# Post-mix scaling on POOL and every fourth raw-score copy on VectorE, in rows of 600 keys and more

## The edit

From group 74 on (604 keys and more, 54 of 128 groups in each batch) the instruction that scales `mix_post` into `post` (128x64, float32) leaves VectorE's list and stands at the head of POOL's step s, for the group s - 5. Of the copies of raw scores to `stage`, those with `p % 4 == 2`, in the second round of a unit with two rounds, move from ACT to VectorE: that is the last unit's pairs 2 and 6, 2 copies of 128x514 in a batch and 4 in all.

```diff
--- before.py
+++ after.py
@@ -889,6 +889,11 @@
 
                 SHORT = 600
 
+                LONG = 600
+
+                def staged_by_vector(u, p, r):
+                    return rounds[u] == 2 and r == 1 and p % 4 == 2
+
                 def qk_count(u, p):
 
                     return 1 if u == 0 else 1 + sum(rounds[1:u]) * PAIRS + rounds[u] * (p + 1)
@@ -1082,6 +1087,14 @@
                         g.tensor_scalar(cell(negmax, t), rowmax[:, t % SMALL, 0:1], rowmax[:, t % SMALL, n - 1:n], -1.0,
                                         ALU.max, ALU.mult).then_inc(max_ready, 1)
 
+                    def scale_post(t):
+
+
+                        pool.wait_ge(rtotal_ready, t + 1)
+                        pool.wait_ge(at_ready, at_count(t - 2))
+                        g.tensor_scalar(post[:, t % 2, :], mix_post[:, :], cell(rtotal, t), None,
+                                        ALU.mult).then_inc(post_ready, 1)
+
                     def check_key(t):
 
 
@@ -1089,6 +1102,8 @@
                         g.tensor_scalar(cell(hit, t), cell(key, t), 0.0, None, ALU.is_gt).then_inc(hit_ready, 1)
 
                     for s in range(T + 5):
+                        if 0 <= s - 5 < T and reach(s - 5) >= LONG:
+                            scale_post(s - 5)
                         if FIRST <= s - 1 < T:
                             second_threshold(s - 1)
                         if FIRST <= s < T:
@@ -1167,6 +1182,13 @@
                         return v.tensor_scalar(out.bitcast(U32), x.bitcast(U32), ALL_BUT_SIGN,
                                                cell(side, t).bitcast(U32), ALU.bitwise_xor, ALU.bitwise_xor)
 
+                    def stage_second(u, p):
+                        dve.wait_ge(qk_ready, qk_count(u, p))
+                        dve.wait_ge(qk_staged, qk_count(u, p) - 1)
+                        n = half[u]
+                        v.tensor_copy(stage[:, p % 2, 2 * n:4 * n].rearrange("p (k n) -> p k n", k=2),
+                                      qk_ps[:, :, 0:n]).then_inc(qk_staged, 1)
+
                     def again_if_missed(t, kt):
 
 
@@ -1197,6 +1219,8 @@
                         v.reciprocal(cell(rtotal, t), cell(total, t)).then_inc(rtotal_ready, 1)
 
                     def scale_post(t):
+                        if reach(t) >= LONG:
+                            return
                         dve.wait_ge(rtotal_ready, t + 1)
                         if t >= 2:
                             dve.wait_ge(at_ready, at_count(t - 2))
@@ -1257,6 +1281,9 @@
                             scale_post(old)
                         if s + 1 < T:
                             copy_mixed(s + 1, TAIL)
+                        u, p = pair_of(s)
+                        if u < UNITS and staged_by_vector(u, p, 1):
+                            stage_second(u, p)
                         if 0 <= kt < FIRST:
                             dve.wait_ge(mix_copied, mix_count(kt))
                             wd = reach(kt)
@@ -1308,6 +1335,9 @@
                             act.wait_ge(written[p % 2], 32 * (4 * (u - 1) + rounds[u] * (p // 2)))
                         n = half[u]
                         for r in range(rounds[u])[part]:
+                            if staged_by_vector(u, p, r):
+                                staged[0] += 1
+                                continue
                             act.wait_ge(qk_ready, staged[0] + 1)
                             a.activation(stage[:, p % 2, 2 * n * r:2 * n * (r + 1)].rearrange("p (k n) -> p k n", k=2),
                                          qk_ps[:, :, 0:n], ACT.Copy).then_inc(qk_staged, 1)

```

## The program it belongs to

```python
q = l2norm(q)
k = l2norm(k)
dots = jnp.einsum('bhid,bhjd->bhij', q, k) * QK_SCALE
dots = jnp.einsum('hg,bgij->bhij', W_pre_th, dots)
dots = jnp.where(causal[None, None], mask_value, dots)
top = jax.lax.top_k(dots, TOPK)[0]
vk = top[..., -1:]
dots = jnp.where(dots < vk, mask_value, dots)
attn = jax.nn.softmax(dots, axis=-1)
attn = jnp.einsum('hg,bgij->bhij', W_post_th, attn)
out = jnp.einsum('bhij,bhjd->bhid', attn, v)
```

## Baseline

| | |
|---|---|
| median of 3 runs | 1761.42 us |
| lowest to highest | 1761.05 to 1763.28 us |
| the profiled execution's own time | 1771.65 us |
| its span | 1770.0 us |
| busy: DVE / PE / ACT / POOL | 78% / 69% / 68% / 48% of the span |
| mean granted TensorE clock | 0.811 of full speed |

### Profiler output for the unedited kernel

How to read it: one execution, slowest core, us unless ns; L and a number is a source line. 1 busy time by engine, 2 the same in 40 slices (tenths; PEclk the granted TensorE clock), 3 DMA queues, 4 the chain that set the end, 5 groups by cost and what they waited for, 6 DMA issues and landing times. The chain is left out here.

```text
span 1770.0 us, 59571 instructions
## 1 busy us (share of the span) xinstructions
PE 1219.5 (69%) x21809; PEld 835.2 (47%) x21809; DVE 1372.7 (78%) x4597; ACT 1198.1 (68%) x2753; POOL 855.9 (48%) x2255
## 2 busy tenths in 40 slices
PE   2589357777787778666636874677767777777565
PEld 1444246555555555446424432565545454445453
DVE  6756167889999999984856652678899999999846
ACT  1256257788899999874223552667889999998722
POOL 1000167777776766551100002777777777665510
PEclk9699555789889999877667995566898999998866
DMA  3041334466667676510030513345556677674100
GB/s 106 5 156 41 56 80 102 115 142 147 157 155 177 176 178 156 128 44 21 0 99 26 158 25 61 87 99 130 140 142 167 167 173 174 165 173 98 23 20 24
DMA packets 248552, 189.95 MB, mean 107 GB/s; under 512 B 119712, under 2 KB 244320, under 8 KB 248176
## 3 DMA queue, kind: packets, MB, share of 16 engines
q1 hardware_dynamic: 248176, 185.43, 42.9%
HBM read 95.14 MB, written 90.21 MB: 105 GB/s over the span
## 5 line engine op out<-in xcount | busy, mean ns | idle before, releaser
L1044 POOL TENSOR_SCALAR a_first<-a_z_tab,a_sigma,a_mv 128x2 f32<-128x2 f32 x240 | 221.1, 921 | 141.4 <-DVE a_sigma L1246 141.0
L1460 PE MATMUL a_at_ps<-a_post,a_probs 64*64 64x64 f32 x10176 | 254.8, 252 | 25.0 <-ACT a_attnT L1359 22.4
L1412 PE MATMUL a_qk_ps<-kT,qT 64*64 64x257 f32 (+14 forms) x2048 | 207.3, 482 | 53.0 <-ACT a_stage L1312 35.5
L1429 PE MATMUL a_mix_ps<-a_regrouped,mix_pre 64*64 64x4 f32 (+62 forms) x2064 | 197.7, 458 | 46.7 <-DMA a_regrouped<-score_scratch 30.0
L1460 PEld LDWEIGHTS a_at_ps<-a_post,a_probs 64*64 64x64 f32 x10176 | 212.8, 160 | 32.4 <-ACT a_attnT L1359 21.4
L1445 PE MATMUL a_o_ps<-a_ones,a_hit 128*1 128x1 f32 x480 | 45.2, 163 | 253.9 <-issue 168.5
L1312 ACT ACTIVATE a_stage<-a_qk_ps 128x514 f32<-128x514 f32 (+14 forms) x256 | 156.5, 612 | 91.5 <-DMA score_scratch<-a_stage 57.9
L1335 ACT ACTIVATE a_unused<-a_mixed,a_negt 128x76 bf16<-128x76 f32 (+29 forms) x240 | 180.5, 752 | 51.0 <-POOL a_negt L1055 47.3
L1124 DVE TENSOR_SCALAR_CACHE_REDUCE a_mixed<-a_mix_ps 128x20 f32<-128x20 f32 (+51 forms) x256 | 179.0, 699 | 35.8 <-PE a_mix_ps L1433 34.7
L1359 ACT ACTIVATE a_attnT<-a_at_ps 128x1024 f32<-128x1024 f32 (+7 forms) x256 | 174.6, 682 | 39.9 <-PE a_at_ps L1460 38.2
L1191 DVE SCALAR_TENSOR_TENSOR a_probs<-a_shifted,a_kth,a_probs 128x76 f32<-128x76 f32 (+29 forms) x240 | 188.4, 785 | 4.5 <-ACT a_hits L1348 4.1
(11 more groups left out here) (172 smaller groups left out, 2570.6 us busy)
## 6 DMA issues: line engine op xcount, KB each, us to landing
score_scratch<-a_stage SPq DMA_DIRECT2D x64, 128.5 KB, 2.6
gate_scratch<-p_gates SPq DMA_DIRECT2D x16, 512.0 KB, 2.6
q_scratch<-p_q_out SPq DMA_DIRECT2D x32, 256.0 KB, 3.5
a_gate_u<-gate_scratch SPq DMA_DIRECT2D x32, 256.0 KB, 3.8
score_scratch<-a_stage SPq DMA_DIRECT2D x32, 241.0 KB, 3.6
qT<-q_scratch SPq DMA_DIRECT2D x60, 128.0 KB, 2.7
score_scratch<-a_stage SPq DMA_DIRECT2D x32, 225.0 KB, 3.2
score_scratch<-a_stage SPq DMA_DIRECT2D x32, 209.0 KB, 3.3
```

Source lines behind the costliest of these rows:

```text
L1044: g.tensor_scalar(first[:, k, :], z_tab[:, t, :], cell(sigma, t), mv[:, k, 0:1], ALU.mult, ALU.subtract).then_inc(threshold[0], 1)
L1412: ins = te.matmul(qk_ps[64 * c:64 * c + 64, k, 0:n], qT[64 * k:64 * k + 64, p, :], kT[64 * k:64 * k + 64, p, a0:a0 + n], start=True, stop= ...
L1429: ins = te.matmul(mix_ps[64 * b:64 * b + 64, c, 0:n], mix_pre[half_rows, :], slot(t)[half_rows, b, n1 * r:n1 * r + n], start=True, stop=no ...
L1460: ins = te.matmul(at_ps[64 * k:64 * k + 64, b, 64 * j:64 * j + 64], probs[half_rows, t % PROBS, a0 + 64 * k:a0 + 64 * k + 64], post[half_r ...
```

## On the chip

The kernel now needs 0.9% more time.

| | before | after |
|---|---|---|
| median | 1761.15 us (20 runs) | 1777.26 us (20 runs) |
| lowest to highest | 1756.63 to 1776.83 us | 1770.14 to 1786.89 us |
| ratio of the times | | 1.009, 95% interval 1.0075 to 1.0104 |
| span of the profiled execution | 1770.0 us | 1780.0 us |
| busy: DVE / PE / ACT / POOL | 78 / 69 / 68 / 48% | 76 / 69 / 67 / 51% |

The account below looks back on a forecast made before the run. VectorE was taken to bound the rows of many keys, ACT close behind. ACT's cap of 0.17 us a step less 0.05 for lateness, taken as 0.13 us x 108 = 14 us, gave 1747 us, 8 times in 10 between 1736 and 1764.

Parts of the forecast that it names:

- What bounds the kernel: Rows of many keys: VectorE bounds, busy 97.64 of 100 us, with ACT at 94.55 and POOL at 67.61.
- the cap that ACT sets: Each 5.65 us step: VectorE loses 0.25 us, but ACT limits the gain to near 0.17 us, 18 us in all.
- The gain in all 108 groups: All scaled groups, 54 a batch: 0.13 us gained in each step, times 108, 14 us in all.
- The lateness of `post`: Turning matmul: POOL scales after its maximum, so the turn is some 0.5 us late, mostly slack; 0.05 us a step charged.
- The strongest way to slower: POOL's second threshold held up 0.4 us every step, ACT idle before its second count: 0.1 us net a step, 1772 us.
- The four moved copies: Staging copies moved from ACT to VectorE, half a pair each: counted as nothing for either engine.

## Review

### Why the prediction was wrong

**What bounds the kernel: right.** It said that VectorE, at 97.6% busy, sets the step in the rows of many keys, with ACT just behind. Taking 252 ns from each step of VectorE shortened the stretch from the masking of group 74 to that of group 108 by 2.8 us in the first batch and 4.8 in the second, 0.11 us a step, and by 5.1 and 4.3 us, 0.14 us a step, with the scaling placed early on POOL. The forecast was 0.13 us a step (its own terms, 0.17 for the cap that ACT sets less 0.05 for lateness, leave 0.12; the slip is 1 us in all).

**The gain in all 108 groups: wrong.** The sum multiplied the 0.13 us by 108. Only 68 of the scaled groups (34 a batch) lie in the stretch where that gain showed. In the rest there was none to be had even with `post` in time: with the scaling early on POOL, groups 108 to 120 took 154.5 us in both batches for 155.6 before. The kernel before had shown this difference, with VectorE at 90.8% from 700 to 800 us.

**The lateness of `post`: the step that failed.** The prediction saw that POOL comes late to the scaling, read a delay of about 0.5 us from one steady step, and took most of it for slack, because in that step ACT copies the turned bank well after it is made; it charged 0.05 us a step. (It said over a microsecond. In the kernel before, the turn of 648.31 ended at 649.35 and the copy began at 650.32, 0.97 us later.)

```profile
...
650.32 0.89 ACT L1359 ACTIVATE a_attnT<-a_at_ps 128x896 f32<-128x896 f32 x1
...
```

The delay is not a fixed half microsecond. On POOL the scaling stands behind the rank instruction, which waits for ACT's third count, which waits for ACT's copy of the previous turn. `post` for one group thus cannot come before the previous group's turn has been copied and counted. In the changed kernel a turn stood 3.00 us until `post` came (from 1685.47), and for 1.88 us of it the inverse row sum was ready and the scaling not begun (until 1687.35). TensorE's idle time before the turning matmuls rose from 8.0 to 33.2 us in 285 us.

**The main cause of the measured 16 us is that `post` comes late, behind these waits.** With the kernel before untouched but for a wait of the turning matmul on those same POOL instructions, it took 1775.8 us against 1760.6, ratio 1.0085; the change itself had 1.009. With the change intact but the scaling put ahead of the rank instruction on POOL, it took 1756.9 us against 1759.3, ratio 0.998. The place in POOL's list decides.

The added wait accounts for groups 108 to 120 in full: 163.8 us in both batches, as in the changed kernel, for 155.6 before. In groups 120 to 127, with the value matmuls taken out (see the clock below), the changed kernel lost 9.7 us in both batches together and the added wait alone 3.7. The other 6.0 us came only where POOL itself did the scaling behind these waits, in up to 1.02 us; with the last unit's scaling back on VectorE 1.9 us of the 9.7 remained. Against these losses stands the gain of 7.5 us in groups 74 to 108.

**The strongest way to slower: there, but small.** The prediction named POOL's second threshold, held up 0.4 us in every step by the longer POOL list, with ACT idle before its second count. From 520 to 805 us ACT's idle time before that count grew from 10.1 to 12.8 us, 9.5 and 11.9 of it put down to the threshold:

```profile
...
L1335 ACT ACTIVATE a_unused<-a_mixed,a_negt 128x652 bf16<-128x652 f32 (+47 forms) x48 | 47.5, 989 | 10.1 <-POOL a_negt L1055 9.5
...
L1365 ACT ACTIVATE a_unused<-a_mixed,a_negt 128x660 bf16<-128x660 f32 (+46 forms) x47 | 46.8, 995 | 12.8 <-POOL a_negt L1060 11.9
...
```

The first line is of the kernel before, the second of the changed one. That is 0.05 us a step, and the added wait of the turn made its loss without any of POOL's work. With POOL also scaling into an unused buffer in every such step, behind the threshold, the kernel before took 1764.0 us against 1760.6, an interval that contains no change. No run has that work ahead of the threshold with `post` still in time, so a small share of this way is not ruled out.

**The four moved copies: counted as nothing, nearly right alone.** Alone they gave 1763.3 us against 1759.3, ratio 1.0031 with an interval from 1.0001 to 1.0062. But together with the late turn one of them kept VectorE waiting 3.75 us for scores, since TensorE makes those behind the turn. With the scaling moved and the copies left on ACT, the kernel still took 1774.5 us against 1759.3, ratio 1.0062.

**What it left out: the clock, a term that the change is not shown to cause.** In groups 120 to 127 TensorE multiplies the attention by the values in four blocks of 64 matmuls. A block took 2.08 us in some places and 3.68 us in others. Two stretches of just these matmuls, with the columns of busy time by stretch; before:

```profile
...
1665.74:1667.82 2.08, 2.08 (x70) 2.01 (x66) 0.72 (x2) 1.97 (x4) 0.40 (x3) 1.00 0.04 8
...
```

and after:

```profile
...
1668.57:1672.25 3.68, 3.68 (x68) 3.56 (x66) 2.07 (x3) 2.32 (x4) 1.96 (x5) 0.50 0.02 4
...
```

The granted clock is 1.00 (2.4 GHz) in the first and 0.50 (1.2 GHz) in the second. But both lengths stand in both kernels: the first batch of the kernel before also has two blocks of 3.68 us. Groups 120 to 127 of both batches with the value matmuls alone (length, busy of PE, PEld and VectorE, clock of the stretch), before:

```profile
...
770.66:817.23 46.57, 11.53 (x256) 10.88 (x256) 0.68 (x1) 0.72 0.04 8
1643.44:1686.89 43.45, 8.34 (x256) 7.79 (x256) 0.69 (x1) 0.88 0.04 9
...
```

and after:

```profile
...
766.39:819.51 53.12, 13.13 (x256) 12.43 (x256) 0.69 (x1) 0.65 0.03 8
1642.42:1696.74 54.32, 14.46 (x256) 13.76 (x256) 0.69 (x1) 0.65 0.03 7
...
```

The value matmuls taken off the length of the stretch leave this, first / second batch, in us:

| kernel | value matmuls | the rest of groups 120 to 127 |
|---|---|---|
| before | 11.53 / 8.34 | 35.04 / 35.11 |
| after | 13.13 / 14.46 | 39.99 / 39.86 |
| scaling moved, copies not | 14.45 / 10.34 | 39.84 / 39.39 |
| copies moved, scaling not | 9.73 / 11.53 | 34.38 / 34.95 |
| last unit's scaling back on VectorE | 12.43 / 14.64 | 35.68 / 36.41 |
| scaling earlier on POOL | 13.66 / 13.60 | 35.51 / 35.11 |
| before, with the wait alone | 9.94 / 12.68 | 36.25 / 37.59 |
| before, with POOL's work alone | 12.48 / 13.72 | 35.28 / 34.98 |

The rest hardly moves with the clock, so the two terms add up. The late scaling on POOL costs 9.7 us of rest in both batches together. The value matmuls account for the other 7.7 us that the changed kernel lost in this stretch against the profile before, and that term belongs to the execution as much as to the change: the kernels with the scaling early on POOL and with the unused scaling added to POOL, both level in time with the kernel before, have 27.3 and 26.2 us of value matmuls for 27.6 in the changed kernel, and the profile before has the least of all, 19.9. (All but the first two rows of the table are the runs of the experiments.)

What TensorE did before a block does not set the two lengths apart by itself: before the second bank of a turn it stood 2.79 and 3.46 us in the changed kernel, but 3.06 and 3.08 us in the kernel before, at the full clock. The Trainium skill (TensorE: Matmul & The Clock Gate, What's actually happening) says that the gate follows how busy the array has been recently. The runs here do not decide on it: the stretch with more waiting in all had the lower clock in the change (0.65 for 0.72 and 0.88), but with the wait alone it was 0.79 and 0.69, and with the scaling early, where the wait is gone, 0.68 and 0.72.

**What stays open.** What makes the clock fall in the last unit was not isolated: the kernel before had 0.72 and 0.88 in the two batches of one execution. One profile of each kernel cannot say whether the late scaling makes low clocks there more frequent. And of the 6.0 us that the added wait did not reproduce it is open how much is the scaling's own time on POOL and how much what it delays behind it.

### What to carry to other kernels

An instruction moved to an idle engine inherits every wait that stands ahead of it in that engine's list. Before counting the busy time saved, follow those waits back: if one of them depends on the consumer of the moved result, even one iteration earlier, the move closes a ring. Choose the slot by what the instructions ahead wait for, not by how idle the engine is: moving the scaling ahead of four other small instructions in POOL's list (two of the rank, the step sizes, the maximum) took the kernel from 1777 to 1757 us, ratios of 1.009 and 0.998 to the kernel before.

### What the runs showed of the hardware

A 128x64 float32 scaling took 534 ns on POOL (mean of 48 in the changed kernel) for 252 on VectorE. The single times fall into two sets: of the 108 on POOL 88 took 0.44 to 0.47 us and 20 took 0.78 to 1.13 us. In all 20 long ones a tensor-scalar instruction of VectorE over 660 to 1028 columns had begun 0.20 us before the scaling to 0.10 us after its start, and the scaling ended 0.32 to 0.35 us after that instruction in 16 of them, 0.09 or 0.25 us in the others. Of the short ones 76 stood beside VectorE's search for maxima (MAX8) over as many columns and were not longer for it, and 5 were joined by such a tensor-scalar instruction only in their last 0.18 to 0.24 us. The Trainium skill (GPSIMD Engine Reference, Specifications) says that GpSimd shares its SBUF interfaces with VectorE and contends with it in one class of VectorE's modes and when VectorE has two inputs in SBUF. The trace agrees as far as the long ones end shortly behind VectorE's instruction; no run here shows in which mode VectorE worked.

A late operand of a matmul can stand in the profile as "issue". In the changed kernel 25.0 us of the turning matmul's idle time had that label and 1.1 us named POOL; in the kernel before with the turn made to wait for POOL's rank and maximum as well, the profile named POOL for 15.4 us; and with the scaling early on POOL "issue" was not named at all.
